# A two-layer perceiver on one core: three changes of instruction order, in the attention's first steps, the experts' gates and the last product

### What does this kernel compute?

```python
# cross-attention, 16 heads
scores = jnp.einsum('bhsr,bhlr->bhsl', q_r, k_r)
attn = jax.nn.softmax(scores, axis=-1)
ctx_c = jnp.einsum('bhsl,bld->bhsd', attn, kv_rope)
...
# MLP, DFF = 1408, 8 experts, 2 chosen per token, rank 16
base_out = jax.nn.silu(gate_base) * up_base @ Wd.T
g_lora = xf @ Ag_e.T @ Bg_e.T * SCALING
u_lora = xf @ Au_e.T @ Bu_e.T * SCALING
h = jax.nn.silu(gate_base + g_lora) * (up_base + u_lora)
d_delta = h @ Ad_e.T @ Bd_e.T * SCALING
acc = acc + d_delta * we[:, None]          # over the experts
return base_out + acc
```

### What was edited?

In the attention's first steps TensorE does the weight fold of step 2 before that step's transposes, ScalarE takes the exponentials of steps 1 and 2 before the copies of step 1, and VectorE takes the maxima of steps 1 and 2 before the reciprocals of steps 0 and 1 and makes the low parts of step 1's tiles after the maximum of step 3. In the MLP, the silu and the product of each gate (f, 2) go before the copy and the subtraction of the gate ahead of it, and the gate (0, 1) goes before the last of four splits. At the end, the down product of tile 1 goes before the closing product of tile 0.

```diff
 def attention_step(n):
...
                   4: [("qr", 1, 0), ("qr", 1, 1)], 5: [("qp", 1, 0), ("qp", 1, 1)], 6: [("qp", 1, 2), ("qp", 1, 3)]}.get(s, [])
+        if s == 2:
+            order[1:] = order[:0:-1]
...
             down(0, range(10, NF))
-            for t in range(T):
-                if t > 0:
-                    down(t, range(NF))
-                if t == 0:
-                    pe.wait_ge(z_made, 1)
-                    pe.wait_ge(bd_in, 16)
+            def expert_out(t):
                 filled(("y4", t), pe.matmul(psum(("y4", t))[:, :], hh[0][:, P * t:P * (t + 1)], bd, start=False, stop=True,
                                             skip_group_check=True))
+            down(1, range(NF))
+            pe.wait_ge(z_made, 1)
+            pe.wait_ge(bd_in, 16)
+            expert_out(0)
+            expert_out(1)
+            for t in (2, 3):
+                down(t, range(NF))
+                expert_out(t)
...
         def _(act):
+            def rounding_order(n):
+                order = attention_step(n)
+                if n == 1:
+                    return order[:1]
+                if n == 2:
+                    return [order[0], order[2]] + attention_step(1)[1:] + [order[1]]
+                return order
             for n in range(STEPS):
-                for x in attention_step(n):
+                for x in rounding_order(n):
...
             um_highs(2)
+            gate(1)
             um_highs(3)
             for k in range(1, len(gates)):
                 f, n = gates[k]
-                gate(k)
+                if k > 1 and n < 2:
+                    gate(k)
+                if k + 1 < len(gates) and gates[k + 1][1] == 2:
+                    gate(k + 1)
                 gated_high(k)
...
         def _(dve):
...
-                        if n < 2:
-                            dve.wait_ge(*emptied(x))
-                            dve.reciprocal(mxs[:, u + 4:u + 6], mxs[:, u + 2:u + 4]).then_inc(recip_made, 1)
+                        if n in (1, 2):
+                            w_ = u - 16
+                            dve.wait_ge(*emptied(("sc", 0, n - 1)))
+                            dve.reciprocal(mxs[:, w_ + 4:w_ + 6], mxs[:, w_ + 2:w_ + 4]).then_inc(recip_made, 1)
+                        if n == 3:
+                            for y in attention_step(1)[1:]:
+                                fold_low1(y)
...
-                    elif x[0] != "wo2" or x[1:] in own:
+                    elif n > 1 and (x[0] != "wo2" or x[1:] in own):
                         fold_low1(x)
...
             um_low(2)
+            gated(1)
             um_low(3)
-            gated(1)
             gated_low(0)
             gated_low(1)
             weight_sums()
             for k in range(2, len(gates)):
-                gated(k)
+                if gates[k][1] < 2:
+                    gated(k)
+                if k + 1 < len(gates) and gates[k + 1][1] == 2:
+                    gated(k + 1)
                 gated_low(k)
```

### Where does the old version spend its time?

The page is one execution under the profiler, slowest core; times in us unless marked ns, Lnnn a source line. Parts: engine busy times, 40 slices in busy tenths (PEclk is TensorE's granted clock), DMA queues, the critical chain, the costliest instruction groups (busy, mean ns, idle before and its releaser), DMA issues.

```text
span 556.5 us, 7737 instructions
## 1 busy us (share of the span) xinstructions
PE 533.6 (96%) x2890; PEld 428.1 (77%) x2890; DVE 357.7 (64%) x710; ACT 281.1 (51%) x518; POOL 165.9 (30%) x200
## 2 busy tenths in 40 slices
PE   6999999999999998999999989989999999999997
PEld 3666787867788875888788778879987877777775
DVE  5888469788799975655565578689655443454400
ACT  5786523497854347563564554543255544663200
POOL 5213630504664051221121136200013324585000
PEclk9999999999999999999999999999999999999999
DMA  8504313260160404213020020301005341200000
GB/s 319 236 2 152 147 81 152 75 228 1 25 268 1 162 1 170 85 21 141 1 96 1 1 94 1 144 1 53 1 1 198 135 154 53 96 10 0 1 38 38
DMA packets 8100, 47.08 MB, mean 85 GB/s; under 512 B 896, under 2 KB 1280, under 8 KB 5120
## 3 DMA queue, kind: packets, MB, share of 16 engines
q1 hardware_dynamic: 8064, 46.59, 22.2%
HBM read 45.54 MB, written 1.05 MB: 84 GB/s over the span
## 4 chain that ended last, share of the span: by engine, by line
PE 64%; DVE 20%; ACT 9%; issue 4%; POOL 1%; DMA 1%; SPq 0%; DVEq 0%; ACTq 0%
PE bank L484 13%; PE bank L486 12%; PE bank L485 12%; PE bank L581 2%; DVE STG L1999 2%; PE bank L863 2%; PE bank L822 2%; PE bank L496 2%; PE bank L1079 2%; PE bank L1080 2%; PE bank L1078 2%; DVE CONST L1531 2%; PE bank L747 1%; PE bank L569 1%; POOL STG L2099 1%
## 5 line engine op out<-in xcount | busy, mean ns | idle before, releaser
L2140 POOL TENSOR_SCALAR PW<-PW,CONST 128x256 f32<-128x256 f32 x64 | 29.8, 478 | 116.2 <-DVE CONST L1900 107.3
L2061 POOL TENSOR_TENSOR RING<-STG,RING 128x512 fp32r<-128x512 f32 (+1 forms) x27 | 31.6, 1199 | 78.8 <-DVE NX L1557 40.3
L1999 DVE TENSOR_TENSOR STG<-STG,bank 128x512 f32<-128x512 f32 x33 | 22.5, 683 | 33.1 <-ACT STG L1467 33.0
L484 PE MATMUL bank<-XT,RING 128*128 128x512 f32 (+1 forms) x104 | 38.3, 368 | 2.3 <-DVE STG L1999 1.4
L1399 ACT ACTIVATE PW<-bank,CONST 128x256 f32<-128x256 f32 x32 | 15.2, 474 | 49.4 <-DVE CONST L1886 49.3
L486 PE MATMUL bank<-XT,RING 128*128 128x512 f32 (+1 forms) x104 | 37.2, 357 | 0.0
L485 PE MATMUL bank<-XT,RING 128*128 128x512 f32 (+1 forms) x104 | 37.1, 357 | 0.0
L719 PE MATMUL bank<-FCT,XT 128*128 128x512 f32 x128 | 31.2, 396 | 0.4 <-DVE X L1704 0.2
L747 PE MATMUL bank<-PJT,HT 128*128 128x512 f32 x128 | 30.4, 394 | 0.9 <-ACT HB L1298 0.7
L2006 DVE TENSOR_TENSOR HS<-STG,HS 128x512 fp32r<-128x512 f32 x22 | 18.7, 850 | 16.0 <-ACT HS L1472 16.0
L484 PE MATMUL bank<-WO,CC 128*128 128x512 f32 x64 | 26.6, 416 | 2.3 <-DVE CC L1504 1.3
(11 more groups left out here) (330 smaller groups left out, 1616.8 us busy)
## 6 DMA issues: line engine op xcount, KB each, us to landing
STG<-in_queries SPq DMA_DIRECT2D x4, 2176.0 KB, 8.8
STG<-in_mlp SPq DMA_DIRECT2D x11, 704.0 KB, 4.1
STG<-in_values SPq DMA_DIRECT2D x4, 1280.0 KB, 6.1
STG<-in_fc SPq DMA_DIRECT2D x4, 1024.0 KB, 6.0
STG<-in_pj SPq DMA_DIRECT2D x4, 1024.0 KB, 4.8
STG<-in_fold_qk SPq DMA_DIRECT2D x1, 2048.0 KB, 10.1
STG<-in_fold_vo SPq DMA_DIRECT2D x1, 2048.0 KB, 7.5
WDF<-in_wd SPq DMA_DIRECT2D x2, 1024.0 KB, 7.7
```

The source lines that it names most:

```text
L484: pe.matmul(o, w[0], m[0], start=start, stop=False, skip_group_check=shared)
L1999: dve.tensor_tensor(hh[k % 2], sg[k % 2], bank[bank_of[x] + 1][:, :], ALU.mult).then_inc(*freed(x))
L2061: last = pool.tensor_tensor(dst[:, s], raw[:, s], high[:, s].bitcast(F32), ALU.subtract)
L2140: last = pool.tensor_scalar(pw[:, b % 4, i, :], pw[:, b % 4, i, :], mxs[:, u + 4 + i:u + 5 + i], 1.0, ALU.mult, ALU.mult)
```

### How fast was the old version?

| what | before |
|---|---|
| time, median of 3 runs | 558.01 us (557.51 to 558.25) |
| profiled execution: time, span | 558.28 us, 556.5 us |
| TensorE (PE) busy | 533.6 us (96%) |
| VectorE (DVE) busy | 357.7 us (64%) |
| ScalarE (ACT) busy | 281.1 us (51%) |
| GpSimd (POOL) busy | 165.9 us (30%) |
| chain that ended last, by engine | PE 64%, DVE 20%, ACT 9%, issue 4% |
| granted TensorE clock | 9 tenths or more in each of 40 slices |

### What happened to the run time?

Change in run time: -1.0%.

| | before | after |
|---|---|---|
| time, median (lowest to highest) | 558.13 us (557.51 to 558.32) | 552.56 us (552.16 to 553.36) |
| ratio of the times, 95% interval | | 0.9896 (0.988 to 0.9912) |
| span of the profiled execution | 556.5 us | 550.5 us |

A forecast was written before the change was run, and what follows sets the result against it. TensorE, busy for 533.6 of 556.5 us, was taken to bound the kernel. The terms, 1.2 + 0.6 + 1.2 + 0.9 = 3.9 us off 558.0, gave 554.1 us, range 552.4 to 556.2.

The forecast's parts named there:

- Expert loop: Expert loop: the next base product's waits for gate (f, 2), 1.4 us in three, nearly end; 1.2 us gained.
- Attention: Attention's start: transposes wait 1.8 us for GpSimd's scaling; maxima first, W subtracted later; about 1.2 us gained net.
- new wait of the fifth scores: Attention: W's two banks stay full longer and the fifth scores need the first; counted within the net 1.2 us.
- strongest way to a slower kernel: Attention: held W banks stop the fifth scores over 5 us, the queue shifts, ending near 559.3 us; slower had chance 0.03.
- First masked gate: Experts' start: the second expert's product waits 0.8 us for this gate, which now passes one of two splits; 0.6 us gained.
- later wait: Whole kernel: some of the 3.9 us may turn into later waits, as older splits and W banks come free later.
- Tail: Kernel's end: the second tile's down product, 33 matmuls, covers TensorE's 0.9 us wait for z; all 0.9 us come off.
- older split: Expert loop: the older hidden tile's split is wanted much later, so the gate can go ahead of its copy; no separate size.

### Why was the prediction right in its direction and wrong in the size of one term?

The main cause of the measured gain is the order of the gates in the expert loop: the silu and the product of gate (f, 2), the gate of the second expert in chunk f, go ahead of the copy and the subtraction for the gate before it, and so the two PSUM banks that the next base product needs come free earlier. With that part alone put into the kernel before, the kernel took 554.4 us beside 558.2, 3.8 us off; with that part alone put back in the changed kernel it took 556.1 us. The whole change took 5.8 us off by the ratio.

**Expert loop, forecast 1.2 us, measured 3.8: the step that failed.** The prediction said that the next base product waits for the gate of (f, 2) "1.4 us in three waits", from the table of TensorE's matmul waits, and counted 1.2 us of them as gained. The wait was the right one, the term three times too small. The loop lost time in nearly every turn, not in three. The weight loads' rows of the same trace had 4.7 us in seven waits there. The starts of the matmuls show the same stops: in a plain turn the base product started 0.53 us behind the matmul ahead of it before, and 0.22 us behind it after, and the matmul behind it lost another 0.1 us. In the matmul row a wait of that size vanishes, because the matmul ahead is drawn 0.39 us long while matmuls start every 0.22 us. The Trainium skill, in Perfetto Trace Analysis, section Tensor Engine Instruction (MATMUL, LD_WEIGHTS), says that the profiler estimates a matmul's end from the size of the instruction instead of observing it. The trace fits that, as the drawn length of 0.39 us exceeds the spacing of 0.22 us.

Three turns only showed in the matmul row, with 0.4 to 0.5 us each. In two of them, late in the loop, the older subtraction took 1.16 and 1.15 us instead of 0.78.

It takes both engines' orders. With the product moved ahead of the older subtraction on VectorE alone, the kernel took 556.2 us, 1.9 us off: the silu still came behind the older copy. With the silu moved ahead of the copy on ScalarE alone, it took 562.7 us, 4.4 us slower: VectorE still did the older subtraction first, and that now got its copy later. The prediction named only the copy as what stands ahead of the gate; VectorE's subtraction stood there too, between the copy and the product.

**Attention, forecast 1.2 us, measured 1.0.** The prediction put both waits of the transposes for GpSimd's scaling, 1.8 us, down to VectorE's order. For the second that held: the third reciprocal came 2.9 us earlier. The first wait did not end, as the first reciprocal came no earlier (216.54 before, 216.61 after); there the gain is the weight fold, which TensorE now does while it waits. The new wait of the fifth scores for the first of the two banks of W (folded weights), which the prediction had counted in, came to 0.80 us in the matmul row; the strongest way to a slower kernel that it named needed over 5 us. The size holds in other executions: from the attention's first maximum to the first gate, the kernel with all but the loop's change gained 1.1 us, and the kernel with the loop's change alone less than 0.1. The shares of the fold and of VectorE's order were read from the traces and not run apart.

**First masked gate, forecast 0.6 us, measured about 0.3.** In the kernel with all but the loop's change, gate (0, 1), the first masked one, came 0.6 us earlier against gate (0, 0), but the first expert's down product then waited 0.6 us, where it had been 0.2, for the split behind that gate. Half of the gain turned into that later wait, as the forecast had cautioned.

**Tail, forecast 0.9 us, measured 0.9, in part by luck.** The lead over the kernel before was 5.04 us at the last gate and 5.94 us at the last addition to x. The 33 matmuls of the second tile cover the wait for z (the summed expert states), and the last tile ends as before. But with the loop's order put back the tail gave 1.2 us: the matmul row of 0.9 us had understated this wait as well. The loop's order costs 0.3 us there, measured with that order alone. In the last turn the first expert's down product soon needs the low part that is now made behind the gate (10, 2), and it stops for it. The prediction had said that the older split is wanted much later; in the last turn it is not.

By the traces, with the 0.3 us from the kernel without the loop's change and the 3.8 us from the one with it alone: 1.0 + 0.3 + 3.8 + 0.9 = 6.0 us, the difference of the two spans, of which the forecast had 3.9.

### What carries over to other kernels?

Where matmuls follow each other closely, read waits of TensorE from the weight loads and from the starts of matmuls, not from the matmul row alone: short stops that recur in each turn hide under drawn ends. The weight loads' rows find such a stop, and the starts size it (0.56 and 0.4 us in a plain turn here). Where a result that frees a bank passes two engines, put it ahead of older work on both; moved on one engine only, the order can cost more than it brings (4.4 us here). A new wait that the reordering makes can be foreseen from the order of banks, as the 0.8 us in the attention were. And where waits end, look at whether the awaited result came earlier or the engine only found other work.

### What did the runs show of the hardware that was not expected?

VectorE's 128x512 subtraction between tiles in SBUF took 0.69 us in most turns, and up to 1.6 us before and 1.78 us after in late turns, where GpSimd was splitting weights, the down weights above all, at the same time. One such turn of the kernel before, all engines:

```profile
483.19 0.59 ACT L1467 ACTIVATE STG<-bank 128x512 f32<-128x512 f32 x1
...
483.39 1.16 DVE L2006 TENSOR_TENSOR H0T<-STG,H0T 128x512 fp32r<-128x512 f32 x1 [0.76 <-ACT H0T L1472]
...
483.96 1.72 POOL L2061 TENSOR_TENSOR WDT<-WDF,WDT 128x512 fp32r<-128x512 f32 x1
...
484.47 0.68 DVE L1999 TENSOR_TENSOR STG<-STG,bank 128x512 f32<-128x512 f32 x1
...
485.20 0.50 PE L484 MATMUL bank<-XT,RING 128*128 128x512 f32 x1 [0.53 <-DVE STG L1999]
```

The silu is over at 483.78, and its product starts at 484.47, right behind the long subtraction. The product, which reads one tile from SBUF and one from PSUM, takes its usual 0.68 us beside the same work of GpSimd. From gate (7, 0) to gate (8, 0) the changed kernel gained 0.68 us (starts 481.94 to 492.29 before, 478.21 to 487.88 after), where most turns gained about 0.45: the long subtraction no longer stands ahead of the gate. The Trainium skill, in Perfetto Trace Analysis, section Optimizing Scalar/DVE Operations, says that GpSimd and VectorE share an SBUF read port. That fits these rows, where both read two SBUF tiles at once, but no run here took GpSimd's work away, so the cause of the stretching was not tested.
